# Later slots for the leaf steps and their first turn in the causal phases

## What was changed

`FINISH` becomes two tables. In the phases that run a causal block, the five leaf steps go from slots 42 to 46 to slots 44 to 48. The first turn of the leaves goes from slot 49 on TensorE and 50 on ScalarE to slots 51 and 52, which puts it behind the first turn of the next block's normed input (TensorE slot 50). In the other phases only ScalarE's part of that first turn moves, from slot 50 to 51. The table that prepares a plain block has `low_k` 0, a subtraction on GpSimd, in slot 7 in place of 6. The common `PREPARE` table is written out twice, with no other difference. The amount of work is the same.

```diff
-FINISH = (
-    ("gates", 0, (35, 37), 38), ("gates", 1, (38, 39), 40),
-    ("leaves", 0, (), 42), ("leaves", 1, (), 43), ("leaves", 2, (), 44), ("leaves", 3, (), 45), ("leaves", 4, (), 46),
-    ("turn_leaves", 0, (49,), 50), ("turn_leaves", 1, (53,), 54),
+FINISH_IN_PLAIN = (
...
+    ("turn_block", 1, (31,), 32), ("gates", 0, (35, 37), 38), ("gates", 1, (38, 39), 40), ("leaves", 0, (), 42),
+    ("leaves", 1, (), 43), ("leaves", 2, (), 44), ("leaves", 3, (), 45), ("leaves", 4, (), 46),
+    ("turn_leaves", 0, (49,), 51), ("turn_leaves", 1, (53,), 54), ("mix", 0, (58, 59), 60), ("mix", 1, (61, 62), 63),
 )
+FINISH_IN_CAUSAL = (
...
+    ("turn_block", 1, (31,), 32), ("gates", 0, (35, 37), 38), ("gates", 1, (38, 39), 40), ("leaves", 0, (), 44),
+    ("leaves", 1, (), 45), ("leaves", 2, (), 46), ("leaves", 3, (), 47), ("leaves", 4, (), 48),
+    ("turn_leaves", 0, (51,), 52), ("turn_leaves", 1, (53,), 54), ("mix", 0, (58, 59), 60), ("mix", 1, (61, 62), 63),
+)
...
-    ("high_k", 0, (), 3), ("rest_k", 0, (), 4), ("middle_k", 0, (), 5), ("low_k", 0, (), 6),
+    ("high_k", 0, (), 3), ("rest_k", 0, (), 4), ("middle_k", 0, (), 5), ("low_k", 0, (), 7), ("high_k", 1, (), 6),
...
-        yield from ((slots, slot, step, i, n - 1) for step, i, slots, slot in FINISH)
+        yield from ((slots, slot, step, i, n - 1) for step, i, slots, slot in (FINISH_IN_CAUSAL if causal(n) else FINISH_IN_PLAIN))
```

More of the change, by code:

```diff
@@ L65 @@
 AHEAD = 4
-FINISH = (
[L74 to L78, removed]
-    ("gates", 0, (35, 37), 38), ("gates", 1, (38, 39), 40),
-    ("leaves", 0, (), 42), ("leaves", 1, (), 43), ("leaves", 2, (), 44), ("leaves", 3, (), 45), ("leaves", 4, (), 46),
-    ("turn_leaves", 0, (49,), 50), ("turn_leaves", 1, (53,), 54),
-    ("mix", 0, (58, 59), 60), ("mix", 1, (61, 62), 63),
-)
@@ L84 @@
-PREPARE = (
-    ("moments", 0, (), 37 - SLOTS), ("moments", 1, (), 38 - SLOTS), ("spread", 0, (), 39 - SLOTS),
[L86 to L90, removed]
-)
@@ L92 @@
-PREPARE_PLAIN = PREPARE + (
-    ("high_k", 0, (), 3), ("rest_k", 0, (), 4), ("middle_k", 0, (), 5), ("low_k", 0, (), 6),
[L94 to L98, removed]
+FINISH_IN_PLAIN = (
+    ("bias_input", 0, (), 1), ("bias_input", 1, (), 3), ("turn_attended", 0, (13,), 14),
+    ("turn_attended", 1, (14,), 15), ("project_out", 0, (18, 19), 20), ("moments", 0, (), 21),
+    ("project_out", 1, (21, 22), 23), ("moments", 1, (), 23), ("spread", 0, (), 24), ("turn_block", 0, (30,), 31),
+    ("turn_block", 1, (31,), 32), ("gates", 0, (35, 37), 38), ("gates", 1, (38, 39), 40), ("leaves", 0, (), 42),
+    ("leaves", 1, (), 43), ("leaves", 2, (), 44), ("leaves", 3, (), 45), ("leaves", 4, (), 46),
+    ("turn_leaves", 0, (49,), 51), ("turn_leaves", 1, (53,), 54), ("mix", 0, (58, 59), 60), ("mix", 1, (61, 62), 63),
+)
@@ new lines @@
+PREPARE_PLAIN = (
+    ("moments", 0, (), 37 - SLOTS), ("moments", 1, (), 38 - SLOTS), ("spread", 0, (), 39 - SLOTS),
+    ("normalize", 0, (), 43 - SLOTS), ("normalize", 1, (), 45 - SLOTS), ("normalize", 2, (), 47 - SLOTS),
+    ("normalize", 3, (), 49 - SLOTS), ("turn_normed", 0, (50 - SLOTS,), 51 - SLOTS),
+    ("turn_normed", 1, (54 - SLOTS,), 55 - SLOTS), ("heads_k", 0, (1, 2), 3), ("heads_k", 1, (3, 5), 6),
+    ("heads_q", 0, (6, 7), 8), ("heads_q", 1, (10, 11), 12), ("values", 0, (26, 27), 28), ("values", 1, (43, 45), 46),
+    ("high_k", 0, (), 3), ("rest_k", 0, (), 4), ("middle_k", 0, (), 5), ("low_k", 0, (), 7), ("high_k", 1, (), 6),
+    ("rest_k", 1, (), 7), ("middle_k", 1, (), 8), ("low_k", 1, (), 9), ("high_q", 0, (), 8), ("rest_q", 0, (), 10),
+    ("middle_q", 0, (), 11), ("low_q", 0, (), 12), ("high_q", 1, (), 12), ("rest_q", 1, (), 13),
+    ("middle_q", 1, (), 14), ("low_q", 1, (), 15),
+)
@@ new lines @@
+PREPARE_CAUSAL = (
+    ("moments", 0, (), 37 - SLOTS), ("moments", 1, (), 38 - SLOTS), ("spread", 0, (), 39 - SLOTS),
+    ("normalize", 0, (), 43 - SLOTS), ("normalize", 1, (), 45 - SLOTS), ("normalize", 2, (), 47 - SLOTS),
+    ("normalize", 3, (), 49 - SLOTS), ("turn_normed", 0, (50 - SLOTS,), 51 - SLOTS),
+    ("turn_normed", 1, (54 - SLOTS,), 55 - SLOTS), ("heads_k", 0, (1, 2), 3), ("heads_k", 1, (3, 5), 6),
+    ("heads_q", 0, (6, 7), 8), ("heads_q", 1, (10, 11), 12), ("values", 0, (26, 27), 28), ("values", 1, (43, 45), 46),
```

## What the kernel has to compute

```python
x = x + attn_a(layernorm(x), qkv_w, qkv_b, out_w, out_b)   # 16 heads of 16, no mask
x = x + ffn(layernorm(x), Wq, routers, leaf_keys, leaf_values, Wout_w, Wout_b)
x = x + attn_b(layernorm(x), Wq, Wk, Wv, Wo)               # rotary, causal mask
x = x + ffn(layernorm(x), Wq, routers, leaf_keys, leaf_values, Wout_w, Wout_b)

def ffn(x, ...):
    gate = sigmoid((x @ Wq.T) @ routers.T)        # 255 nodes of a tree of depth 8
    leaf_prob = ones(256)
    for level in range(8):                        # product of g or 1 - g down each path
        leaf_prob = leaf_prob * branch(gate, level)
    return (leaf_prob @ leaf_values) @ Wout_w.T + Wout_b
```

## The kernel as it stood

| | before |
|---|---|
| time, median of 3 runs (range) | 1147.68 us (1147.36 to 1148.82) |
| the profiled execution's own time | 1149.23 us |
| its span in the profile | 1147.4 us |
| TensorE (PE) busy | 1077.9 us, 94% |
| VectorE (DVE) busy | 887.2 us, 77% |
| ScalarE (ACT) busy | 762.0 us, 66% |
| GpSimd (POOL) busy | 307.0 us, 27% |
| mean granted TensorE clock | 0.988 |

### One profiled run, no edit

How to read it: one execution, slowest core, us unless ns; L and a number is a source line. 1 busy time by engine, 2 the same in 40 slices (tenths; PEclk the granted TensorE clock), 3 DMA queues, 4 the chain that set the end, 5 groups by cost and what they waited for, 6 DMA issues and landing times.

```text
span 1147.4 us, 18953 instructions
## 1 busy us (share of the span) xinstructions
PE 1077.9 (94%) x6164; PEld 543.9 (47%) x6164; DVE 887.2 (77%) x2481; ACT 762.0 (66%) x1565; POOL 307.0 (27%) x339
## 2 busy tenths in 40 slices
PE   5899999999999999999999999999999898989986
PEld 3323444544445445554455544454444454544544
DVE  4887787788868897787977888688886878887834
ACT  3577767667776678766777667765786666666552
POOL 3011111014113250323304142131504435272210
PEclk9999999999999999999999999999999999999989
DMA  7150502302215031411315022051311304021001
GB/s 238 50 127 19 129 20 58 90 19 93 74 40 122 25 119 30 124 43 38 111 37 130 20 83 84 23 126 38 103 46 57 110 21 128 28 92 49 20 20 37
DMA packets 79778, 80.97 MB, mean 71 GB/s; under 512 B 13088, under 2 KB 68672, under 8 KB 79680
## 3 DMA queue, kind: packets, MB, share of 16 engines
q1 hardware_dynamic: 79616, 79.73, 24.4%
q0 software_dynamic: 64, 0.03, 0.0%
HBM read 20.71 MB, written 8.39 MB: 25 GB/s over the span
## 4 chain that ended last, share of the span: by engine, by line
PE 64%; DVE 21%; ACT 5%; issue 3%; SPq 3%; POOL 2%; DMA 1%; DVEq 0%; POOLq 0%; ACTq 0%
PE ps_work L1297 14%; PE ps_out L1206 13%; PE ps_max L1160 12%; PE ps_key L1182 12%; PE ps_work L1336 8%; DVE neg_max L909 8%; PE ps_work L1262 4%; DVE scratch L1066 3%; ACT probs L790 2%; SPq L531 2%; DVE ps_max L905 2%; DVE scratch L1096 2%; DVE scratch L1069 2%; PE ps_work L1216 1%; ACT turned_block L811 1%
## 5 line engine op out<-in xcount | busy, mean ns | idle before, releaser
L790 ACT ACTIVATE probs<-ps_key 128x512 f32<-128x512 f32 (+3 forms) x1024 | 515.2, 520 | 304.6 <-PE ps_key L1182 299.1
L909 DVE TENSOR_REDUCE neg_max<-ps_max 128x1 bf16<-128x512 f32 x512 | 337.4, 685 | 87.7 <-PE ps_max L1160 86.2
L1160 PE MATMUL ps_max<-k_stack,q_stack 96*128 96x512 bf16 (+3 forms) x1024 | 348.9, 345 | 28.9 <-DVE neg_max L909 11.4
L1182 PE MATMUL ps_key<-q_stack,k_stack 97*128 97x512 bf16 (+3 forms) x1024 | 348.7, 344 | 14.7 <-ACT probs L790 10.4
L905 DVE CUSTOM_DVE_ANT_0 ps_max<-ps_max,mask_b 128x128 f32<-128x128 f32 (+3 forms) x512 | 247.3, 503 | 105.5 <-PE ps_max L1160 103.2
L1206 PE MATMUL ps_out<-probs,v_ones 128*32 128x512 f32 (+3 forms) x2048 | 234.5, 530 | 0.6 <-POOL probs L681 0.6
L1160 PEld LDWEIGHTS ps_max<-k_stack,q_stack 96*128 96x128 bf16 x1024 | 99.4, 97 | 283.5 <-DVE neg_max L909 109.1
L681 POOL TENSOR_SCALAR_AFFINE_SELECT probs<-probs 128x512 f32<-128x512 f32 x128 | 82.3, 643 | 402.1 <-ACT probs L790 401.6
L1182 PEld LDWEIGHTS ps_key<-q_stack,k_stack 97*128 97x128 bf16 x1024 | 100.8, 99 | 137.8 <-ACT probs L790 88.5
L1206 PEld LDWEIGHTS ps_out<-probs,v_ones 128*32 128x32 f32 x2048 | 40.4, 108 | 73.5 <-issue 63.7
L905 DVE DVE_READ_ACCUMULATOR2_ANT neg_max<- 128x1 bf16 x512 | 72.9, 142 | 0.0
(11 more groups left out here) (93 smaller groups left out, 1251.3 us busy)
## 6 DMA issues: line engine op xcount, KB each, us to landing
k_stack<-k_part SPq DMA_DIRECT2D x108, 128.0 KB, 2.4
q_stack<-q_part SPq DMA_DIRECT2D x108, 128.0 KB, 2.4
k_stack<-k_part SPq DMA_DIRECT2D x42, 256.0 KB
q_stack<-q_part SPq DMA_DIRECT2D x42, 256.0 KB
x_in<-in_x SPq DMA_DIRECT2D x8, 512.0 KB, 4.2
q_stack<-shift_rows SPq DMA_DIRECT2D x256, 1.0 KB, 1.7
x_again<-in_x SPq DMA_DIRECT2D x8, 512.0 KB, 3.9
spill<-x_plain SPq DMA_DIRECT2D x8, 512.0 KB, 2.8
```

What stands on the lines that cost most here:

```text
L790: act.activation(probs[step % RING][:, j, q0:T], ps_key[slot % 2][:, 0:T - q0], ACT.Exp, scale=SCALE).then_inc(on["exp_done"], 1)
L909: dve.tensor_reduce(out=dst, in_=src, axis=AX_X, op=ALU.max, negate=True)\
L1160: pe.matmul(dst[:, 0:keys], q_stack[n % 2][0:SPLIT_ROWS, h, P * qt:P * qt + P], k_stack[n % 2][0:SPLIT_ROWS, h, 0:keys], start=True, stop= ...
L1182: pe.matmul(ps_key[slot % 2][:, 0:T - q0], k_stack[n % 2][0:STACK_ROWS, h, P * kb:P * kb + P], q_stack[n % 2][0:STACK_ROWS, h, q0:T], star ...
```

## Timing with the edit

About level: a run takes 0.48% less time than it did.

The changed kernel takes 1141.56 us (median of 10 runs, 1139.88 to 1145.78) against 1147.39 us before (10 runs, 1145.65 to 1152.2): 5.8 us less, a ratio of 0.9952 with a 95% interval of 0.9936 to 0.9969. Both kernels have 18953 instructions. The profiled execution took 1141.19 us, with a span of 1139.5 us against 1147.4 us.

What follows compares the result with a forecast made beforehand. The prediction took VectorE as full at the causal phases' leaf steps and TensorE as setting the time almost everywhere else. Its terms, 1.6 + 0.9 + 1.6 = 4.1 us, rounded down to 3.7, gave 1144.0 us, range 1139.5 to 1149.0 us.

Steps and rivals of the forecast that it cites:

- The bound: Leaf steps of the causal phases: VectorE is the full engine there; almost everywhere else TensorE sets the time.
- the four windows behind it: Four 6 us windows at causal leaf steps: VectorE busy 5.86, 5.89, 5.90, 5.09 us; TensorE 4.77, 4.77, 4.57, 5.03 us.
- about a third of it back, 1.6 us: Four windows at causal leaf steps: of TensorE's 4.9 us idle time, about a third returns, 1.6 us.
- a third is 0.9 us: Four late causal phases: TensorE idles 0.66 us per window, 2.6 us in sum; a third returns, 0.9 us.
- one of them to go, 1.6 us: Two clock falls in the four windows, to 0.73 and 0.72, cost 3.3 us; one goes with waits split, 1.6 us.
- off the path: One-slot moves for ScalarE and GpSimd were claimed to lie off the path; no time was counted for them.
- The strongest way to the other side: Leaves collide with turns and wide exponentials; clock falls stay, two more come, 2 x 1.6 us: about 1151 us; slower: 0.19.

## Review

### Why the prediction came out right in its sum and not in its terms

The forecast was 3.7 us less, 1144.0 us; the measured median is 5.8 us less, 1141.56 us. The direction and the range held. That the sum came as near as it did is partly luck, since its errors have opposite signs: one term was too large, two were too small, and one cost was put at nothing.

**The main cause.** On TensorE's path stood the leaf operations on VectorE, between the row maxima, and in the last phase the first turn of the leaves (their transposes on TensorE and the copy on ScalarE), which waits for them. Moving the leaf steps and the turn together two slots later in the causal phases is the whole gain: with that part alone the kernel took 1140.23 us against 1147.96 us. With the leaf steps alone moved it took 1163.65 us, and with the turn alone 1152.21 us, so neither is the cause by itself. By the lengths of slots 44 to 55 at a whole clock, the shorter waits give 4 x 0.25 us in phases 4, 6, 8 and 10 and 0.60, 0.61 and 0.94 us in phases 12, 13 and 14, and by the wait itself 1.08 us in phase 15, 4.2 us in sum. The plain part of the change takes 1.3 us of that back, which leaves 2.9 us.

**The bound.** It was said that VectorE and not TensorE limits the leaf steps of the causal phases. This held: with leaf levels 1 to 7 left out there, TensorE's idle time in slots 44 to 55 of phase 4 went from 11.32 - 9.80 = 1.52 us to nothing, the stretch lost 2.04 us, and the kernel took 1133.18 us against 1147.59 us. One of the four windows behind it does not show it: that of phase 10, 780 to 786 us, has VectorE busy 5.09 us beside TensorE's 5.03 us, because it begins inside the second of the three waits.

**Phases 4, 6, 8 and 10, "about a third of it back, 1.6 us".** The windows were to give a third of TensorE's 4.9 us of idle time back. That was too much: 0.25 us each, 1.0 us. The reason given failed in one step. The two slots ahead of the leaves were to let VectorE catch up, but slots 42 and 43 kept their lengths of 0.68 and 1.26 us. What shrank is slots 46 to 48, and slots 49 to 51 grew, as the wait of 0.82 us gave way to one of 0.98 us two slots later. The other reason was that the key steps of 512 columns give TensorE and ScalarE work of their own beside the leaves. They hid little: slots 46 and 47 lost 1.45 us, and the four slots with such a key step, 48 to 51, grew from 3.98 to 5.17 us.

**Phases 12 to 15, "a third is 0.9 us".** The four late causal phases were to give a third of their idle time back, counted as 0.66 us each. That was too little, by more than any other term of the waits: 2.15 us came in phases 12 to 14 and 1.08 us in phase 15. One window of phase 13 was taken for all four, but TensorE's idle time in slots 44 to 55 was 0.70, 0.70, 1.58 and 3.34 us. Phase 14 had more to give (10.15 us went to 9.21 us), and in phase 15 TensorE waited 2.04 us for the last leaf operation in one piece, which the sum did not have. With the change in phases 4, 6, 8 and 10 alone the kernel was only 2.6 us faster, against 7.7 us with it in all eight.

**The clock, "one of them to go, 1.6 us".** Of two falls of the granted clock one was to go. The direction held and the size was low for the profiled pair, by 2.5 us. The two falls, in phases 6 and 10, are both gone, 1.31 and 1.40 us by the stretches at either clock. In phase 15 slots 52 to 57 went from 6.54 us at a clock of 0.54 to 5.12 us at 0.74, another 1.4 us that the forecast did not count. The kernel after has three falls early in phases 12 to 14, where before there was one, and this pair shows no loss by it: slots 16 to 39 of the three phases took 83.41 us before and 83.19 us after.

That TensorE's standing still brings the fall is supported from both ends. With the leaf steps alone moved, waits of up to 2.77 us brought a fall in each of phases 4, 6, 8 and 10. With the leaves and the turn both moved, three kernels have twelve such phases in their profiles, and none has one. With the waits of before, two in eight have one, so the twelve are no proof by themselves.

With the waits' 2.9 us the clock's 4.1 us make 7.0 of the 7.9 us between the two profiled spans. The medians are only 5.8 us apart, and of these the waits are 2.9 us and the clock the likely rest. The runs by their mean clock fit that. At 0.991, the highest that both kernels reach, nine of the 40 later runs of before took 1143.64 to 1145.5 us and three of the ten after 1139.88 to 1141.63 us, 2.65 us less by the medians. At 0.990 five runs before took 1146.8 to 1147.96 us and three of after 1139.93 to 1141.19 us, 6.7 us less. So the mean clock, on average 0.988 before and 0.989 after, does not tell what the falls cost, as that depends on where they stand. How often they come in these slots no run but the profiled ones shows, so the clock's share stays argued.

The Trainium skill's page "TensorE: Matmul & The Clock Gate", section "What's actually happening", says that a gate in front of the array lets through half or all of the 2.4 GHz pulses, depending on how busy the engine has been. The traces agree: the granted clock is 1.00 or half of it, and the fall in phase 15 of the kernel before comes behind a wait of 2.04 us. The same page of the Trainium skill, in its section "A second HAM failure mode: psum-queue depth-cycling", tells of a kernel whose clock went down and up by small idle times between matmul groups that cycle through PSUM banks. The waits of 0.42, 0.82 and 0.28 us on a ring of three score banks are waits of this kind, though the profile before shows a fall behind them in two of four phases only.

**The moves of one slot, "off the path".** ScalarE's part of the turn in the plain phases and one GpSimd step were to be free. This was wrong for ScalarE's. With the plain part alone the kernel took 1148.88 us against 1147.96 us, and slots 48 to 55 of the five plain phases from 3 to 11 grew from 34.99 to 36.27 us. It was right for the GpSimd step, whose slots kept their length within 0.01 us.

**The strongest way to the other side.** It had the leaves collide with the turns and the wide exponentials, and a fall of the clock in each of phases 4, 6, 8 and 10. With the leaf steps moved and the turn left where it was, the four falls came and the kernel took 1163.65 us, but through another step: TensorE waited 2.77 us at the turn for the last leaf operation. In the change itself the collision took back 1.20 of 1.45 us in phases 4 and 8 and brought no fall.

### What to carry to other kernels

When two engines are coupled by a short ring of banks, moving a burst of work by a few slots mostly moves the stall; the gain is what the slots behind it can hide, and it has to be summed slot by slot in every kind of phase, the last one above all. A producer and the in-order consumer that waits for it belong in one move: tried one at a time, each of the two moves here lost, 15.7 us with the producer moved alone and 4.3 us with the consumer. A step is not off the path because its engine is busy only 66% of the time: one slot's delay on ScalarE cost 0.25 us in each of five phases.

### What was not expected of the hardware

- The same waits in the same order do not always bring a fall of the clock. The kernel before has identical waits in phases 4, 6, 8 and 10, and its profile shows the fall in 6 and 10 only; with the plain part alone moved, which leaves these waits as they are, it shows none in the four. So one profile gives the price of a fall, 1.3 to 1.4 us there, and not how often it comes.
- What a fall costs depends on where it stands. It was 1.31 us in phase 6, where TensorE has work nearly all the time. In slots 16 to 39 of phases 12 to 14 TensorE was idle for 13 of 83 us before. Over the eight kernels profiled, these slots of phase 14 took 27.14 to 27.41 us with a fall at slot 24 and 27.23 to 27.39 us with none. Those of phase 13 took 27.49 to 28.07 us with one such fall and 27.11 to 27.37 us with none. Those of phase 12 took 29.63 to 29.95 us with a fall at slots 35 to 37 and 28.02 us in the one kernel with none.
- Outside such falls a stretch can repeat to the hundredth: that of slots 44 to 55 is 11.08 us in all four early phases of the kernel after, and 11.08 or 11.09 us in two other kernels with the same order there. Differences of 0.25 us there, far under the spread of 6 us between runs, can be read from one trace. Not every stretch is so steady: slots 46 and 47 of the plain phases 3 to 11 differ by up to 0.24 us between the profiles before and after, with the same order in them.
